# A cross-attention pipeline whose TensorE runs keys, value products, transposes, values and scores in another order, with two PSUM banks given fixed jobs

### What does this kernel compute?

```python
def _L0_xattn_ref(x, cond, mask, wq, bq, wk, bk, wv, bv, wo, bo):
    B, N, C = x.shape            # 16, 64, 256
    L = cond.shape[1]            # 1601
    H = NUM_HEADS                # 16
    D = C // H                   # 16
    q = _w8a8_linear(x, wq, bq).reshape(B, N, H, D).transpose(0, 2, 1, 3)
    k = (cond @ wk.T + bk).reshape(B, L, H, D).transpose(0, 2, 1, 3)
    v = (cond @ wv.T + bv).reshape(B, L, H, D).transpose(0, 2, 1, 3)
    scores = jnp.einsum('bhnd,bhld->bhnl', q, k) * inv_sqrt_d + mask[:, None]
    attn = jax.nn.softmax(scores, axis=-1)
    o = jnp.einsum('bhnl,bhld->bhnd', attn, v)
    o = o.transpose(0, 2, 1, 3).reshape(B, N, C)
    return _w8a8_linear(o, wo, bo)

x = x + _L0_xattn_ref(_layernorm(x), ctx_2048, mask, ...)
x = x + _L0_attn_ref(_layernorm(x), ...)
x = x + _L0_ffn_ref(_layernorm(x), ...)
```

### What was edited?

On TensorE a slot went turn 0, turn 1, keys, values, turn 2, turn 3, scores, output piece, `pv` of n - 1; it now goes turn 0, turn 1, keys, `pv` of n - 1, turn 2, turn 3, values, output piece, scores. Keys and the output pieces always use `bank_x`, values and `pv` always `bank_c`. ScalarE copies the result of `pv` in the same slot, behind the keys, where it copied it a slot later at the front; its copy of the values moves behind the copies of groups 2 and 3. VectorE's output pieces stand ahead of the masking of the slot's scores, where they stood behind it. VectorE now copies group 2 in place of ScalarE in each fourth slot (`j == 3`) of all tiles. Before, the copies were shared out otherwise only in the last eight slots: there VectorE copied groups 0 and 2, and ScalarE groups 1 and 3.

```diff
-            ENDS = SLOTS * TILES - PAIRS
-
             def copies_act(n):
 
-                return 3 * n - max(n - ENDS, 0)
+                return 3 * n - n // 4
 
             def copies_dve(n):
 
-                return n + max(n - ENDS, 0)
+                return n + n // 4
 
             def after(e, s, n):
 
...
-            bank_v = [bank_x, bank_c]
...
+                        if n and n % 4 == 0:
                             pe.wait_ge(s_td, copies_dve(n))
                         else:
                             after(pe, s_ta, copies_act(n) - 1)
                     elif g == 1:
                         after(pe, s_ta, copies_act(n))
-                    elif (g == 2) == (n < ENDS):
+                    elif g == 2:
                         pe.wait_ge(s_ta, copies_act(n) + 1)
                     else:
                         pe.wait_ge(s_td, copies_dve(n) + 1)
...
-                def pv(n, u, b, project):
+                def pv(n, u, b, valued):
...
-                    if project:
-                        pe.wait_ge(s_klo, 10 + n)
+                    if valued:
+                        pe.wait_ge(s_vo, VN * (b + 1) + u % PAIRS)
                     else:
-                        pe.wait_ge(s_oc, n - 1)
...
-                    bank = bank_v[(u + 1) % 2]
+                        after(pe, s_oc, n)
...
-                            if u % PAIRS == 1:
-                                after(pe, s_oc, n - 2)
-                            else:
-                                pe.wait_ge(s_vo, VN * (b + 1) + max(u % PAIRS - 1, 0))
+                            pe.wait_ge(s_klo, 8 + n)
...
-                            keys(pe, 2 * i + (h + 2) // 2, 4 * (h % 2) + j, bank_v[u % 2])
-                        if valued:
-                            if first and u == 1:
-                                pe.wait_ge(s_klo, 9)
-                            after(pe, s_oc, n - 1)
-                            values(pe, u % PAIRS - 1, bank_v[(u + 1) % 2])
+                            keys(pe, 2 * i + (h + 2) // 2, 4 * (h % 2) + j, bank_x)
+                        if not (first and u == 0):
+                            pv(n - 1, u - 1 if u else SLOTS - 1, 2 * i + (u - 1) // PAIRS,
+                               (u - 1) % PAIRS > 0 and not (last and u > PAIRS))
                         turn(i, u, 2)
                         turn(i, u, 3)
+                        if valued:
+                            pe.wait_ge(s_oc, n)
+                            values(pe, u % PAIRS - 1, bank_c)
+                        if u in (4, 8, 10, 12, 14) and not (first and u != 12):
+                            if project:
+                                pe.wait_ge(s_klo, 9 + n)
+                            elif u == 8:
+                                pe.wait_ge(s_klo, 8 + n)
+                            elif u == 10:
+                                pe.wait_ge(s_oqt, i)
+                            elif u == 12:
+                                pe.wait_ge(s_y, i)
+                            else:
+                                pe.wait_ge(s_tok, B - 1)
+                            if u in (4, 12):
+                                tokens(b - 1, 1 - u // PAIRS)
+                            else:
+                                front_pe(pe, i - 1, {8: 0, 10: 1, 14: 2}[u], bank_x)
                         hh, c = (h + 2, 0) if j == 3 else (h + 1, j + 1)
                         if not (last and hh > 3):
                             scores(i, hh, c)
-                        if u % PAIRS == 4 and not (first and u == 4):
-                            if valued:
-                                pe.wait_ge(s_vo, VN * (b + 1) + u % PAIRS)
-                            else:
-                                pe.wait_ge(s_oc, n - 1)
-                            tokens(b - 1, 1 - u // PAIRS, bank_v[(u + 1) % 2])
-                        if u in (8, 10, 14) and not first:
-                            if valued:
-                                pe.wait_ge(s_vo, VN * (b + 1) + u % PAIRS)
-                            else:
-                                pe.wait_ge(s_oc, n - 1)
-                            front_pe(pe, i - 1, {8: 0, 10: 1, 14: 2}[u], bank_v[(u + 1) % 2])
-                        if not (first and u == 0):
-                            pv(n - 1, u - 1 if u else SLOTS - 1, 2 * i + (u - 1) // PAIRS, project)
...
-                pe.wait_ge(s_oc, SLOTS * TILES - 1)
-                tokens(B - 1, 1, bank_v[1])
+                pe.wait_ge(s_xnt, LASTI)
+                tokens(B - 1, 1)
...
-                    front_pe(pe, LASTI, step, bank_v[0])
+                    front_pe(pe, LASTI, step, bank_c)
...
-                    if g == (0 if n < ENDS else 1):
+                    if g == 0:
                         after(act, s_pv, n - 1)
...
-                        if not (first and u < 2):
-                            uo = (u - 2) % SLOTS
-                            if uo % 4 == 0:
-                                after(act, s_om, 4 * i + (u - 2) // 4 - 1)
-                            out_copied(n - 2, uo)
                         early = j != 3 and not (last and u + 1 >= SLOTS)
                         late = j == 3 and not (last and u + 1 >= SLOTS)
                         if early:
                             exp(i, u + 1)
-                        turned_out(i, u, 0 if n < ENDS else 1)
+                        turned_out(i, u, 0)
                         if project:
-                            keys_high(act, 4 * (h % 2) + j, 9 + n, bank_v[u % 2])
+                            keys_high(act, 4 * (h % 2) + j, 9 + n, bank_x)
+                        if not (first and u == 0):
+                            uo = (u - 1) % SLOTS
+                            if uo % 4 == 0:
+                                after(act, s_om, 4 * i + (u - 1) // 4 - 1)
+                            out_copied(n - 1, uo)
                         if late:
                             exp(i, u + 1)
-                        if valued:
-                            values_out(act, 1 - u // PAIRS, u % PAIRS - 1, VN * (b + 1) + u % PAIRS, bank_v[(u + 1) % 2])
-                        if n < ENDS:
+                        if j != 3:
                             turned_out(i, u, 2)
                         turned_out(i, u, 3)
+                        if valued:
+                            values_out(act, 1 - u // PAIRS, u % PAIRS - 1, VN * (b + 1) + u % PAIRS, bank_c)
                         if u in (8, 10, 14) and not first:
-                            front_act(act, i - 1, {8: 0, 10: 1, 14: 2}[u], bank_v[(u + 1) % 2])
+                            front_act(act, i - 1, {8: 0, 10: 1, 14: 2}[u], bank_x)
...
-                for n in (SLOTS * TILES - 2, SLOTS * TILES - 1):
-                    out_copied(n, n % SLOTS)
+                out_copied(SLOTS * TILES - 1, SLOTS - 1)
                 for step in range(3):
-                    front_act(act, LASTI, step, bank_v[0])
+                    front_act(act, LASTI, step, bank_c)
...
                     for u in range(SLOTS):
                         n = SLOTS * i + u
                         h, j = u // 4, u % 4
-                        if n < ENDS:
-                            turned_out(i, u, 1)
-                        else:
-                            turned_out(i, u, 0)
+                        turned_out(i, u, 1)
+                        if not (last and h >= 2):
+                            keys_low(dve, 4 * (h % 2) + j, 9 + n, bank_x)
+                        if j == 3:
                             turned_out(i, u, 2)
-                        if not (last and h >= 2):
-                            keys_low(dve, 4 * (h % 2) + j, 9 + n, bank_v[u % 2])
+                        if u % PAIRS == 4 and not (first and u == 4):
+                            b = 2 * i + u // PAIRS - 1
+                            tokens_out(b, i if u > PAIRS else i - 1, 1 - u // PAIRS)
+                        if u in (4, 5, 11, 13) and not first:
+                            front_dve(dve, i - 1, {4: 0, 5: 1, 11: 2, 13: 3}[u])
                         hh, c = (h + 2, 0) if j == 3 else (h + 1, j + 1)
                         if not (last and hh > 3):
                             masked(i, hh, c)
-                        if u % PAIRS == 4 and not (first and u == 4):
-                            b = 2 * i + u // PAIRS - 1
-                            tokens_out(b, i if u > PAIRS else i - 1, 1 - u // PAIRS, bank_v[(u + 1) % 2])
-                        if u in (4, 5, 11, 13) and not first:
-                            front_dve(dve, i - 1, {4: 0, 5: 1, 11: 2, 13: 3}[u])
```

More of the change, by code:

```diff
@@ L704, in turn @@
                         pe.wait_ge(s_exp, n + 1)
-                        if n > ENDS:
+                        if n and n % 4 == 0:
                             pe.wait_ge(s_td, copies_dve(n))
@@ L727, in pv @@
                         pe.wait_ge(s_vo, VN * b + VN)
-                    if project:
-                        pe.wait_ge(s_klo, 10 + n)
```

(27 more changed lines are left out.)

### What does the profiler show before the change?

One profiled execution on the slowest core, in us unless ns is written; L12 is line 12 of the kernel. 1 busy time (PEld: TensorE's weight loads), 2 busy tenths in 40 slices (PEclk: granted clock), 3 DMA queues, 4 the chain that ended last, 5 costly groups with the idle time before them and its releaser, 6 DMA issues. The chain is left out here.

```text
span 1132.9 us, 30531 instructions
## 1 busy us (share of the span) xinstructions
PE 1056.4 (93%) x11938; PEld 919.9 (81%) x11938; DVE 691.1 (61%) x1849; ACT 627.1 (55%) x1229; POOL 396.2 (35%) x416
## 2 busy tenths in 40 slices
PE   3899999999999999999999999997588789999998
PEld 3679889889888888988988888886366678888887
DVE  7756666666666756666666666675367445555555
ACT  1546766776767667676677676766223222223222
POOL 5133152251432524325234153201325514444431
PEclk9879999999999999999999999999698589999999
DMA  6122030230321303303023031102000005343341
GB/s 174 47 73 75 17 89 25 67 85 10 89 54 41 89 2 94 74 16 94 16 75 80 16 89 46 22 2 73 28 2 3 1 17 144 97 117 109 98 124 61
DMA packets 37761, 69.01 MB, mean 61 GB/s; under 512 B 4848, under 2 KB 29168, under 8 KB 37632
## 3 DMA queue, kind: packets, MB, share of 16 engines
q1 hardware_dynamic: 37632, 67.23, 21.6%
HBM read 66.11 MB, written 1.11 MB: 59 GB/s over the span
## 5 line engine op out<-in xcount | busy, mean ns | idle before, releaser
L909 DVE CUSTOM_DVE_ANT_0 probs<-scores,mask 128x384 f32<-128x384 f32 (+1 forms) x384 | 200.4, 572 | 137.7 <-PE attn_out L696 71.4
L717 PE MATMUL turned<-ident_f,probs 128*128 128x128 f32 (+1 forms) x1664 | 233.6, 278 | 15.7 <-ACT probs_t L846 9.1
L837 ACT ACTIVATE probs<-probs,neg_max 128x1601 f32<-128x1601 f32 x128 | 208.5, 1629 | 13.8 <-DVE neg_max L917 13.8
L717 PEld LDWEIGHTS turned<-ident_f,probs 128*128 128x128 f32 (+1 forms) x1664 | 183.0, 141 | 30.1 <-ACT probs_t L846 10.0
L846 ACT ACTIVATE probs_t<-turned 128x512 f32<-128x512 f32 x376 | 167.7, 482 | 16.7 <-PE turned L717 16.7
L647 POOL TENSOR_TENSOR out_masked<-out_copied,group 128x512 f32<-128x512 f32 x32 | 33.3, 1042 | 286.8 <-ACT out_copied L853 286.8
L1433 PE MATMUL turned<-x_high,wgu_parts 128*128 128x512 f32 x400 | 128.4, 403 | 0.8 <-PEq L1030 0.7
L168 POOL TENSOR_TENSOR ctx_parts<-ctx_raw,ctx_parts 128x768 fp32r<-128x768 f32 x64 | 115.0, 1797 | 5.1
L923 DVE COPY probs_t<-turned 128x512 f32<-128x512 f32 x136 | 93.7, 689 | 17.4 <-PE turned L717 15.9
L696 PE MATMUL scores<-keys_hi,queries 32*128 32x384 f32 (+1 forms) x768 | 87.1, 401 | 4.8 <-DVE neg_max_chunks L909 2.5
L194 PE MATMUL kv_proj<-ctx_parts,w_kv 128*128 128x384 f32 x384 | 85.5, 359 | 1.5 <-POOL ctx_parts L168 1.5
(11 more groups left out here) (224 smaller groups left out, 2000.2 us busy)
## 6 DMA issues: line engine op xcount, KB each, us to landing
ctx_raw<-in_ctx_t SPq DMA_DIRECT2D x48, 384.0 KB, 3.5
mask<-in_mask SPq DMA_DIRECT2D x32, 400.2 KB, 6.2
ctx_raw<-in_ctx_t SPq DMA_DIRECT2D x16, 450.0 KB, 3.8
wgu<-in_w_gu SPq DMA_DIRECT2D x25, 256.0 KB, 3.9
combine_rows<-combine_rows SPq DMA_DIRECT2D x20, 256.0 KB, 3.9
wdn<-in_w_dn SPq DMA_DIRECT2D x25, 128.0 KB, 3.7
combine_rows<-combine_rows SPq DMA_DIRECT2D x4, 448.0 KB, 3.7
combine_rows<-combine_rows SPq DMA_DIRECT2D x4, 384.0 KB, 3.7
```

The costliest lines, as they stand in the source:

```text
L717: mm = pe.transpose(bank_t[g % 2][0:rows, q * P:(q + 1) * P], sm[(u // 4) % 2][u % 4][:, lt * P:lt * P + rows], ident_f[:, :])
L837: act.activation(sm[m][j][:, :], sm[m][j][:, :], ACT.Exp, bias=nmin[:, m, j:j + 1], scale=-1.0, accum_out=sums[s][:, 4 * m + j:4 * m + j + ...
L909: dve.tensor_tensor_reduce(out=sm[m][j][:, CO[c]:CO[c] + CH[c]], in0=bank_4[j][:, 0:CH[c]], in1=mk[s][:, CO[c]:CO[c] + CH[c]], scale=-1.0, ...
```

### How long did it take before?

| | |
|---|---|
| time, median of 3 | 1134.21 us (1132.88 to 1136.13) |
| profiled execution, its own time | 1134.72 us |
| its span in the trace | 1132.9 us |

### What happened to the run time?

Change in run time: +1.1%.

The changed kernel takes 1147.82 us (median of 4, 1147.25 to 1151.07) against 1135.17 us for the kernel before (median of 4, 1132.88 to 1136.72): a ratio of 1.0109, 95% interval 1.0089 to 1.0128, so about 12.6 us slower. The prediction said 1150 us, slower, in 1130 to 1168 us.

What follows compares the result with a forecast made beforehand. The prediction took TensorE to bound the attention. Its terms, 7 us for changes between kinds of product plus 10 for VectorE's pieces, made about 17 us slower: 1150 us, range 1130 to 1168.

Steps and rivals of the forecast that it cites:

- What bounds the attention: TensorE in the attention: busy 98.8 of 100 us at full clock with unchanged matmuls, so order wins only few idle tenths.
- The term for VectorE's pieces: VectorE's output pieces ahead of the masking delay group 1's copy: two long pieces a tile, 1 to 2 us each, some 10 us.
- the row that it leaned on: One VectorE output piece, 413.70 to 415.88 in the kernel before, after which the copy came 0.34 us late for TensorE.
- The step that failed: Claim that output pieces standing ahead of VectorE's masking delay the copy of group 1, which next-slot transposes need.
- The term for TensorE's changes between kinds of product: Four changes a slot on TensorE instead of three, 0.05 to 0.1 us on about 110 slots: 5 to 11 us slower.
- the way in which the change could end faster: Value products between keys and transposes hide copy waits (6.0 of 12.2 us), last slots gain 4 us: about 1125 us, chance 0.17.
- The last eight slots: Final slots, waiting for copies and masking, TensorE busy 93.2 of 120 us: new split loses about as much as it wins.

### Why was the prediction right, and where its steps were not?

**The main cause.** The change costs 12.6 us (1135.2 to 1147.8 us), and 10 of them are one wait. In the sixth of a tile's 16 slots TensorE's last group of transposes waits for VectorE's copy of the second of four groups (group 1), which frees its bank: 1.55 us in six tiles and 1.04 in the last, because VectorE first does the token output, the first of its output pieces and the masking, and the new order brings TensorE to that group earlier. With the first two of these pieces moved one slot later, so that the first comes behind the copy, and nothing else changed, the kernel took 1137.6 us, against 1136.0 us for the kernel before. The trace gives the same sum: that slot is 1.69 us longer in six tiles and 1.19 in the last, 11.3 of the 13.3 us by which the span grew.

**What bounds the attention** was read rightly: TensorE, at full clock (granted clock 1.00, the 2.4 GHz level, in both traces from 300 to 760 us), with the same matmuls in both. So the order could win or lose only by waits.

**The term for VectorE's pieces: right in kind, met in size by luck.** The prediction charged some 10 us to two long pieces of a tile that stand ahead of the masking, at 1 to 2 us each; over seven tiles that makes 14 to 28 us, not 10. Measured, it is 10 us, from one piece, and not because it stands ahead of the masking. Nor did the row that it leaned on, a copy 0.34 us late for TensorE, stand for all tiles: it is the only wait of the transposes' loads for that copy between 170 and 740 us in the kernel before (0.3 us in all), and its slot took 7.20 us there and 6.88 in the other five middle tiles.

The step that failed is that the place ahead of the masking is what delays the copy. VectorE works in order, so the copy comes behind both, whichever is first. What counts is the sum of work ahead of the copy, against the time TensorE takes from the scores to groups 2 and 3 of the next slot. The new order cut that time from 5.00 to 3.66 us, since the values no longer lie between; with the same pieces put ahead of the masking in the kernel before, where that time is long, it took 1140.9 us, only 5 us more than before. With the front pieces put back behind the masking the new order took 1178.3 us, 30 us more and not less: an estimated 11 us for the place itself, most of the rest lies in slots with longer VectorE operations and a lower clock behind TensorE's longer waits. With the token output behind the masking as well it took 1202.6 us. The other long piece (four operations of 0.42, 0.43, 0.43 and 0.18 us) runs ahead of the masking while VectorE waits for scores: its slot and the next grew by 0.16 and 0.10 us, about as ordinary slots did (0.13), while behind the masking it cost 1.3 us a tile. Only the first piece, which needs the token output of its own slot, cannot start earlier.

**The term for TensorE's changes between kinds of product: the cost came, and so did a gain that the sum left out.** The prediction put 5 to 11 us on one more change in a slot. Eleven ordinary slots of a tile are on average 0.13 us longer, over seven tiles some 10 us. But the four slots with few or no values are together 0.88 us shorter, over seven tiles some 6 us. In the two without values TensorE had idled 0.53 us between keys and group 2, until ScalarE had copied group 0, and there the value products now stand. With the last eight slots (below), 1.6 us net are left when VectorE's first two pieces are moved out of the way (1137.6 against 1136.0 us; ratio 1.0019, interval 1.0003 to 1.0035). The prediction had named this, value products between keys and transposes that hide waits for copies, as the way in which the change could end faster, and had put it at nothing in its sum; it is real, but too small to end faster. The idle time that the term counted is there: ahead of transposes, value products and scores together the loads idled 52.9 us before (15.2, 12.2 + 8.7 and 16.8) and 70.0 us (30.5, 26.1 and 13.4) with those pieces moved, between 170 and 740 us. That the 0.13 us a slot come from the changes of product alone was not tried by itself.

The Trainium skill, "TensorEngine Tiling (Array Packing)", Key Properties, says that a change of tiling mode, not just of tile, drains TensorE. This case agrees for most such changes: by the starts and ends of the loads in both traces (medians of 79 to 127 cases) the first load idles 0.25 us where value products follow on keys or scores and where transposes follow on scores (128 x 128 to 128 x 32, 32 x 128 to either), and 0.14 to 0.17 us ahead of scores; but only 0.04 us from value products back to transposes, which shows no such drain.

**The last eight slots** were said to lose about what they win, so this term was put at nothing. They won: from the start of the first to the start of the last of them the changed kernel took 27.8 us where the kernel before took 30.4, both at granted clock 1.00. Which part of the change won this was not tried.

**The sum.** Forecast were 17 us, measured 12.6: some 10 for VectorE's copy as said, and some 2 for all the rest in place of 7. That the total came out near owes something to luck, since the 10 did not follow from the prediction's own 1 to 2 us a piece.

### What carries over to other kernels?

When an engine's program is reordered, count for each of its partners the time between what that partner waits for and what waits for it; here a slot of nearly unchanged length left VectorE 1.3 us less, and only the slot with the most work showed it. A piece of work that can be moved belongs, on an in-order engine, where the engine waits anyway, or behind the copy that the bounding engine needs next. Changing places with a neighbour ahead of that copy helps only if it fills a wait or changes how long the operations last. A wait in one slot of sixteen hardly shows in busy shares (TensorE 93% in both kernels); a table of slot lengths shows its place.

### What did the hardware show?

VectorE's small operations on 128 x 256 elements do not have one price. The same normalising operation took 1.61 us in six of its eight runs in the changed kernel and 0.40 to 0.41 in the last two (L588); in the kernel before, those six took 0.79 to 0.83. A long one begins during an operation of GpSimd and ends 0.15 us behind it; in the last two GpSimd had no such operation under way:

```profile
L588 DVE TENSOR_SCALAR x_tile<-o_all,front_mean_var,front_rstd x8: 404/1611/1611, 242.2 to 820.4; 128x256 f32<-128x256 f32 x8
```

VectorE and GpSimd in the changed kernel, at one of the six:

```profile
431.28 1.61 DVE L588 TENSOR_SCALAR x_tile<-o_all,front_mean_var,front_rstd 128x256 f32<-128x256 f32 x1
...
431.06 1.69 POOL L166 TENSOR_TENSOR ctx_parts<-ctx_raw,ctx_parts 128x768 fp32r<-128x768 f32 x1
```

GpSimd's operation ends at 432.75, VectorE's at 432.89. The conversion of 1.65 us in the run with the front pieces behind the masking (0.29 us in the changed kernel) fell on such an operation too. The Trainium skill, "SBUF — State Buffer", Who interferes with whom, says that VectorE in a two-port mode (which `tensor_scalar` can enter) and GpSimd share a port pair that one holds for a whole instruction; these rows agree. That this lengthened TensorE's wait in that run, and with it the stretch at granted clock 0.50, was seen in its trace and not tried by itself.
